# Rounded activations as packed int8, turned two values to a 16-bit word

### What does this kernel compute?

```
y = einsum('bct,bcd->bdt', x, weights[conditions])
h = bitlinear(y, w1)          # w1: 1024 x 256
g = gelu(h)
out = x + bitlinear(g, w2)    # w2: 256 x 1024

bitlinear(x, w):
    s = 127 / max(max|x| over the row, 1e-5);  xq = clip(round(x * s), -128, 127) / s
    t = 1 / max(mean|w|, 1e-5);                wq = clip(round(w * t), -1, 1) / t
    return xq @ wq.T
```

### What does the change do?

GpSimd (VectorE for the last tile) multiplies g by its inverse step and writes int8, where it wrote f32 with the magic constant. Two neighbouring int8 values are read as one f16 word, so a tile is turned by four transposes; the turned words fill half of the PSUM bank. The copy to g_t reads them as int8 and converts to bf16, without the offset. Row p of block c of the turned words now holds values 2p and 2p+1 of the block, so `down` takes every other column of g_t as its stationary operand, and the one-time transposes of w2 read every other row to match.

```diff
-        g_mag = sb("g_mag", [P, RING, H], F32)
+        g_int = sb("g_int", [P, RING, H], I8)
...
+        def every_other(row, c, part):
+            return row.rearrange("p (c n two) -> p c n two", c=HK // 2, two=2)[:, c, :, part]
...
             def round_tile(k):
-                nc.gpsimd.tensor_scalar(g_mag[:, k, :], g[:, k, :], g_inv[:, k:k + 1], MAGIC,
-                                        ALU.mult, ALU.add).then_inc(g_mag_ready, 1)
+                nc.gpsimd.tensor_scalar(g_int[:, k, :], g[:, k, :], g_inv[:, k:k + 1], 1.0,
+                                        ALU.mult, ALU.mult).then_inc(g_int_ready, 1)
...
-                for c in range(HK):
+                pairs = g_int[:, k, :].bitcast(F16)
+                for c in range(HK // 2):
                     ins = nc.tensor.transpose(turned[:, c * P:(c + 1) * P],
-                                              halves(g_mag[:, k, c * P:(c + 1) * P]), ident[:, :])
+                                              pairs[:, c * P:(c + 1) * P], ident[:, :])
...
                 for c in range(HK):
-                    ins = nc.tensor.matmul(sums[:, 0:D], g_t[:, k, c * P:(c + 1) * P], w2_t[:, c, :],
+                    ins = nc.tensor.matmul(sums[:, 0:D], every_other(g_t[:, k, :], c // 2, c % 2), w2_t[:, c, :],
                                            start=(c == 0), stop=(c == HK - 1))
...
                     for c in range(DK):
-                        at = c * H + (n * per_bank + k) * P
+                        h = n * per_bank + k
                         ins = nc.tensor.transpose(bank[:, k * D + c * P:k * D + (c + 1) * P],
-                                                  halves(w2_mag[:, at:at + P]), ident[:, :])
+                                                  every_other(halves(w2_mag[:, c * H:(c + 1) * H]), h // 2, h % 2),
+                                                  ident[:, :])
...
-            nc.vector.tensor_scalar(g_mag[:, k, :], g[:, k, :], g_inv[:, k:k + 1], MAGIC,
-                                    ALU.mult, ALU.add).then_inc(last_rounded, 1)
+            nc.vector.tensor_scalar(g_int[:, k, :], g[:, k, :], g_inv[:, k:k + 1], 1.0,
+                                    ALU.mult, ALU.mult).then_inc(last_rounded, 1)
...
-            nc.vector.tensor_scalar(g_t[:, k, :], gt_ps[:, :], -HALF_OFFSET, None, ALU.add).then_inc(last_turned, 1)
+            nc.vector.tensor_copy(g_t[:, k, :], gt_ps[:, 0:H // 2].bitcast(I8)).then_inc(last_turned, 1)
...
-                nc.scalar.activation(g_t[:, k, :], turned[:, :], ACT.Copy, bias=-HALF_OFFSET).then_inc(g_t_ready, 1)
+                nc.scalar.activation(g_t[:, k, :], turned[:, 0:H // 2].bitcast(I8), ACT.Copy).then_inc(g_t_ready, 1)
```

More of the change, by code:

```diff
@@ L33 @@
 U32 = mybir.dt.uint32
+I8 = mybir.dt.int8
 ALU = mybir.AluOpType
@@ L165, in adaln_ffn @@
         g_inv_ready = sem("g_inv_ready")
-        g_mag_ready = sem("g_mag_ready")
+        g_int_ready = sem("g_int_ready")
         gt_ps_ready = sem("gt_ps_ready")
@@ L372, in turn @@
                 else:
-                    pe.wait_ge(g_mag_ready, s + 1)
+                    pe.wait_ge(g_int_ready, s + 1)
                 if isinstance(s, int) and s == TILES - 2:
@@ L720, in gelu @@
                 if not isinstance(s, int) or s >= RING:
-                    act.wait_ge(g_mag_ready, s - RING + 1)
+                    act.wait_ge(g_int_ready, s - RING + 1)
                 nc.scalar.activation(g[:, k, :], h_ps[k % 2][:, :], ACT.Gelu_apprx_tanh,
```

### What does the profiler show before the change?

How to read it: one execution, slowest core, us unless ns; L and a number is a source line. 1 busy time by engine, 2 the same in 40 slices (tenths; PEclk the granted TensorE clock), 3 DMA queues, 4 the chain that set the end, 5 groups by cost and what they waited for, 6 DMA issues and landing times.

```text
span 112.0 us, 2778 instructions
## 1 busy us (share of the span) xinstructions
PE 100.5 (90%) x824; PEld 71.6 (64%) x824; DVE 97.5 (87%) x277; ACT 83.7 (75%) x113; POOL 49.0 (44%) x55
## 2 busy tenths in 40 slices
PE   0878994678999999999999999999999997999990
PEld 0423761346776777777777777787868685767860
DVE  5369789999889999898989898989898989999781
ACT  4028579188898897979797888888797979799810
POOL 6568767244524352616171717171616162534300
PEclk9999999999999999999999999999999999999999
DMA  1998355764402631353135305430202020202025
GB/s 22 310 285 284 85 186 187 212 185 110 111 0 83 200 100 19 107 180 101 20 104 177 105 12 120 161 105 12 94 0 94 0 94 0 94 6 97 0 94 187
DMA packets 14427, 12.15 MB, mean 108 GB/s; under 512 B 4308, under 2 KB 13652, under 8 KB 14420
## 3 DMA queue, kind: packets, MB, share of 16 engines
q1 hardware_dynamic: 14020, 11.41, 33.4%
q0 software_dynamic: 400, 0.66, 2.0%
HBM read 7.34 MB, written 4.72 MB: 108 GB/s over the span
## 4 chain that ended last, share of the span: by engine, by line
PE 71%; DVE 11%; issue 5%; DMA 4%; ACT 4%; POOL 1%; SPq 1%; ACTq 0%; POOLq 0%
PE o_ps L399 20%; PE h_ps L362 20%; PE y_ps L351 12%; PE gt_ps L383 12%; DMA w_in<-in_w 4%; DVE g_max L530 3%; PE yt_ps L329 3%; PE h_ps L399 2%; DVE y_max L506 1%; PE h_ps L422 1%; DVE mix L582 1%; ACT g L722 1%; POOL g_mag L307 1%; DVE w_mag L587 1%; PE h_ps L445 1%
## 5 line engine op out<-in xcount | busy, mean ns | idle before, releaser
L307 POOL TENSOR_SCALAR g_mag<-g,g_inv 128x1024 f32<-128x1024 f32 x31 | 35.5, 1145 | 50.1 <-DVE g_inv L548 50.1
L530 DVE TENSOR_REDUCE g_max<-g 128x1 f32<-128x1024 f32 x32 | 38.8, 1212 | 2.7 <-ACT g L722 2.5
L722 ACT ACTIVATE g<-h_ps,h_scale 128x1024 f32<-128x1024 f32 x32 | 35.8, 1120 | 3.0 <-PE h_ps L362 3.0
L729 ACT ACTIVATE g_t<-gt_ps 128x1024 bf16<-128x1024 f16 x30 | 30.8, 1027 | 9.5 <-PE gt_ps L383 9.5
L362 PE MATMUL h_ps<-w_t,y_t 128*128 128x512 bf16 x128 | 32.7, 379 | 0.8 <-DVE y_t L525 0.8
L399 PE MATMUL o_ps<-w_t,g_t 128*128 128x256 bf16 x224 | 29.0, 273 | 0.1
L399 PEld LDWEIGHTS o_ps<-w_t,g_t 128*128 128x128 bf16 x224 | 21.8, 98 | 8.8 <-issue 0.5
L383 PE MATMUL gt_ps<-ident,g_mag 128*128 128x128 f16 x248 | 18.9, 219 | 0.8 <-POOL g_mag L307 0.4
L383 PEld LDWEIGHTS gt_ps<-ident,g_mag 128*128 128x128 f16 x248 | 16.2, 98 | 4.1 <-POOL g_mag L307 0.8
L351 PE MATMUL y_ps<-x_all,mix 128*128 (+1 forms) x64 | 17.9, 403 | 0.4 <-ACT mix L743 0.4
L362 PEld LDWEIGHTS h_ps<-w_t,y_t 128*128 128x128 bf16 x128 | 11.2, 98 | 9.0 <-DVE y_t L525 1.2
(11 more groups left out here) (67 smaller groups left out, 64.8 us busy)
## 6 DMA issues: line engine op xcount, KB each, us to landing
out<-x_all SPq DMA_DIRECT2D x15, 256.0 KB, 2.2
x_all<-in_x SPq DMA_DIRECT2D x7, 512.0 KB
w_in<-in_w SPq DMA_DIRECT2D x2, 512.0 KB, 4.4
w_in<-in_w SPq DMA_DIRECT2D x4, 256.0 KB, 3.0
x_all<-in_x SPq DMA_DIRECT2D x2, 256.0 KB, 5.2
mix_dram<-mix_samples SPq DMA_DIRECT2D x1, 512.0 KB, 3.1
mix<-mix_dram SPq DMA_DIRECT2D x24, 16.0 KB, 1.8
out<-x_all SPq DMA_DIRECT2D x2, 128.0 KB, 1.9
```

What stands on the lines that cost most here:

```text
L307: nc.gpsimd.tensor_scalar(g_mag[:, k, :], g[:, k, :], g_inv[:, k:k + 1], MAGIC, ALU.mult, ALU.add).then_inc(g_mag_ready, 1)
L530: nc.vector.tensor_reduce(g_max[:, k:k + 1], g[:, k, :], AX.X, ALU.max, apply_absolute_value=True).then_inc(g_max_done, 1)
L722: nc.scalar.activation(g[:, k, :], h_ps[k % 2][:, :], ACT.Gelu_apprx_tanh, scale=h_scale[:, k:k + 1]).then_inc(g_ready, 1)
L729: nc.scalar.activation(g_t[:, k, :], turned[:, :], ACT.Copy, bias=-HALF_OFFSET).then_inc(g_t_ready, 1)
```

### How long did it take before?

| | |
|---|---|
| median of 3 runs | 114.73 us (113.61 to 114.93) |
| profiled execution, first to last instruction | 112.0 us |
| PE (TensorE matmul) busy | 100.5 us, 90% |
| DVE (VectorE) busy | 97.5 us, 87% |
| ACT (ScalarE) busy | 83.7 us, 75% |
| POOL (GpSimd) busy | 49.0 us, 44% |
| granted TensorE clock | 1.000 |
| chain that ended last | PE 71%, DVE 11%, issue 5%, DMA 4%, ACT 4% |

### Faster or slower?

The edit saved 0.72% of the run time.

The changed kernel took 113.61 us (113.09 to 114.63, 20 runs) where the kernel before took 114.57 us in the same comparison (113.61 to 116.88, 20 runs): a ratio of 0.9928, 95% interval 0.9907 to 0.9950. It is faster, by 0.7%, about 1 us and not 4. The predicted time was 110.5 us, and the measured one lies above the range of 109.0 to 112.8 us.

A forecast was written before the change was run, and what follows sets the result against it. TensorE set the pace; after the change VectorE would, near 5.1 us a pair, nearly together with TensorE. Gains of 4.8 us in the loop and about 0.9 behind it, three quarters counted as 4.2, gave 110.5 us, range 109.0 to 112.8.

The forecast's parts named there:

- TensorE sets the pace before, at 5.51 us a pair: Loop of the kernel before: TensorE alone forms the chain of waits for two thirds of it, 5.51 us a pair.
- Half the turns cost half: TensorE's turns of each tile: four take 0.22 us of chain where eight took 0.45, so TensorE needs 5.06 us a pair.
- VectorE becomes the limit near 5.1 us: Loop after the change: VectorE, idle 0.4 us a pair, sets the pace near 5.1 us, nearly together with TensorE.
- three quarters of 0.4 us a pair: Loop: at most 0.4 us a pair to be had, three quarters counted on because two almost full engines hinder each other.
- The last quad and the tiles behind it give up to 0.22 us each, 0.9 us: Last quad and two tiles behind it, without the next quad's stage beside them: at most 0.22 us a tile, about 0.9.
- the loop's 4.8 us: Loop: the most to be had over its 12 pairs, at 0.4 us a pair.
- as many elements as before: Copy out of PSUM: its element count stays the same; no extra time was named for it.
- The named risk, int8 output slowing GpSimd: GpSimd's rounding, 1.12 us: if conversion stretched it to 3.0 us, GpSimd would set 6 us a pair, about 121 us.
- The strided load of g_t: Second product, loading g_t with a stride of two elements: 98 ns as for dense g_t, so nothing added.

The follow-up runs named there:

- the two tried here: Changed kernel, every second step reordered: ScalarE's copy to g_t before rounding y, 114.71 us; VectorE's work on the pair of y before the maximum of g, 116.53 us.

### Why the prediction missed

**The main cause.** TensorE's relief was real, and the loop could not use it, because a ring of work through ScalarE and VectorE lay just under TensorE's 5.51 us a pair: VectorE's y_inv (the inverse step of the mixed rows y), ScalarE's y_mag (y rounded with it), its copy of a turned tile of g, its gelu, VectorE's maximum of that g, then, in VectorE's program order, y_t (the copy of a turned y), the maximum of y and the next y_inv. It took 5.435 us a pair. In the kernel before it had set VectorE's pace already for the first four pairs (21.76 us in both kernels), and over eleven pairs the loop gained 0.50 us. Cutting half of VectorE's maximum at the tiles on this ring brought the changed kernel from 113.61 to 109.09 us; the same cut at the tiles beside it left 113.25 us and 5.42 us a pair.

**TensorE sets the pace before, at 5.51 us a pair: right for most of the loop.** It was busy for 60.21 of 60.28 us, at 5.51 us a pair by its own turns. But VectorE's first four pairs went at the ring's pace while TensorE fell behind, which the rows from 60 us on could not show.

**Half the turns cost half: right.** Four turns of a tile took 0.22 us of chain where eight took 0.45, and TensorE alone would have allowed about the predicted 5.06 us a pair: with the ring cut short by half a maximum, the loop ran at 5.055 us.

**"VectorE becomes the limit near 5.1 us", from idle time, and three quarters of 0.4 us a pair: wrong, and this is the step that failed.** The prediction subtracted each engine's idle time from the period and took the rest as what that engine needs. The rows of before named the releaser of VectorE's idle time, gelu, and this was no slack but VectorE's place in the ring. Removing two further turns from each tile of the changed kernel, 2.2 us of TensorE, changed neither loop (59.79 us for 59.78) nor time (113.59 us for 113.61). Removing 5.7 us of VectorE's busy time beside the ring took 0.17 us from the loop. Even without the ring the predicted limit was too low: when ScalarE rounded half of y, VectorE waited for no other engine, and a pair took 5.22 us. VectorE was busy for 55.06 of those 57.46 us; of the other 2.40, 2.0 lay between g_inv and the next x_all, 0.9 of it in two gaps four pairs apart. Such time is neither busy time nor slack.

The ring could have been added up from the timeline of the kernel before, start to start (VectorE's and ScalarE's rows of one pair; start, length, operation, idle before):

```profile
61.25 0.84 ACT L713 ACTIVATE y_mag<-y_ps,y_inv 128x256 f32<-128x256 f32 x2
...
61.96 1.04 ACT L729 ACTIVATE g_t<-gt_ps 128x1024 bf16<-128x1024 f16 x1
...
62.87 1.14 ACT L722 ACTIVATE g<-h_ps,h_scale 128x1024 f32<-128x1024 f32 x1
...
64.04 1.22 DVE L530 TENSOR_REDUCE g_max<-g 128x1 f32<-128x1024 f32 x1 [0.17 <-ACT g L722]
...
65.18 0.41 DVE L525 TENSOR_SCALAR y_t<-yt_ps 128x512 bf16<-128x512 f16 x1
...
66.42 0.17 DVE L516 RECIPROCAL y_inv<-y_step 128x2 f32<-128x2 f32 x1
...
66.80 0.83 ACT L713 ACTIVATE y_mag<-y_ps,y_inv 128x256 f32<-128x256 f32 x2
```

From y_mag to the next y_inv everything is back to back: 66.42 - 61.25 = 5.17 us. Only the last step, 0.38 us from y_inv to y_mag, has air: ScalarE is still at its other gelu, ahead of which it had waited 0.84 us for TensorE's turn. Where y_mag waits for y_inv alone, the step took 0.27 us early in this trace (33.72 to 33.99 us) and 0.20 and 0.28 us in turn in the changed kernel's (61.61 to 61.81, 66.98 to 67.26). The ring needs 5.37 to 5.45 us, so about 0.1 us of TensorE's 5.51 a pair was to be had, not 0.4.

The Trainium skill ("Perfetto Trace Analysis", section "Identifying the Most-Contended Engine") says to find the engine with the highest occupancy and to optimize it first, and takes VectorE's occupancy as a fair measure of how close it is to its limit. This case's runs bear out the measure, and not that any work of that engine counts: VectorE was busy for 55.87 of the changed loop's 59.78 us, 93%, and about a tenth of that work, cut at one place, shortened the loop by 4.17 us, and at another by 0.17.

**The last quad and the tiles behind it give up to 0.22 us each, 0.9 us: right in size, but a loss was left out.** Six tiles are turned behind the loop, and 0.9 us is 0.22 for four of them; three quarters of this and of the loop's 4.8 us are 4.3 us and not 4.2, which changes little. From the loop's last y_t to the last tile's g_inv (its inverse step) 0.78 us were gained. Of these 0.67 came after TensorE, in both kernels, had waited for the last y_mag (95.20 to 105.69 us and 95.27 to 105.09): about 0.22 for each of the three tiles turned on that way. And 0.50 us went back to the last tile's copy on VectorE, which the prediction had passed over with "as many elements as before": out of int8 it took 1.21 us, out of f16 0.69. With the turns halved and f16 kept, that copy took 0.68 us and the kernel 113.1 us, in place of 113.61. The Trainium skill ("VectorE: DVE Perf Modes", section "Mode 2×_1P") makes 16-bit elements a condition for two results a cycle; the two copies of 1024 elements agree, the one out of f16 being the faster.

**The named risk, int8 output slowing GpSimd: did not come.** Rounding took 1117 ns for 1119. The strided load of g_t as TensorE's stationary operand stayed at 98 ns, as predicted.

### What carries over to other kernels?

Idle time of an engine is slack only if the instruction it waits for can come earlier; where its releaser in turn waits for this engine, in the program orders of both, the period of that ring is a limit like a busy engine's, and is added up start to start along one round. Before taking work off a full engine, add up the next ring too: here it lay less than 0.1 us a pair below. And read a loop from its first round: here the first four pairs of the kernel before already went at the pace of the changed one. To find which engine or ring holds a loop, cut the same work at two places and keep every order; a reordering can make a ring of its own or lengthen an engine's sequence, as the two tried here did.

### What did the runs show of the hardware?

- GpSimd writes int8 from f32 as fast as f32 (1117 ns and 1119 ns for 128x1024), and ScalarE reads packed int8 out of PSUM as fast as f16 (1023 ns and 1029 ns). VectorE does not: its plain copy out of int8 took 1.21 us, its addition out of f16 0.69.
- A stationary operand with every second 16-bit column loads in 98 ns, as long as a dense one.
- A VectorE that waits for no other engine still shows idle time: in the loop with the pair's work put ahead of the maximum of g it was busy for 57.79 of 61.75 us. The difference, 0.36 us a pair, is about as much as the prediction had taken for slack.
